# TensorE and VectorE evaluate the branch on the edge types amid the second half, in a graph attention layer

**Profiler page.** How to read it: one execution, slowest core, us unless ns; L and a number is a source line. 1 busy time by engine, 2 the same in 40 slices (tenths; PEclk the granted TensorE clock), 3 DMA queues, 4 the chain that set the end, 5 groups by cost and what they waited for, 6 DMA issues and landing times.

```text
span 71.5 us, 1159 instructions; the slowest of 8 cores (70.0 to 71.5 us)
## 1 busy us (share of the span) xinstructions
PE 61.7 (86%) x401; PEld 57.4 (80%) x401; DVE 43.1 (60%) x121; ACT 31.1 (43%) x64; POOL 29.1 (41%) x41
## 2 busy tenths in 40 slices
PE   4977999999999999969999999999999999990000
PEld 4957999999978889739889999989999999980000
DVE  1003164594499842999559419439797696998500
ACT  5242840690696009330463368420703379347000
POOL 5350464354049991893009920000007380266400
PEclk9999999988888888999999999999999999999955
DMA  0998998999999810000000000000000000714550
GB/s 0 238 139 256 306 253 276 328 362 305 351 314 289 307 82 0 0 5 0 0 0 0 9 0 0 0 0 0 5 0 9 0 0 0 277 62 168 202 181 13
DMA packets 4390, 8.47 MB, mean 118 GB/s; under 512 B 605, under 2 KB 3358, under 8 KB 4382
## 3 DMA queue, kind: packets, MB, share of 16 engines
q1 hardware_dynamic: 4382, 8.36, 38.0%
HBM read 6.79 MB, written 1.57 MB: 117 GB/s over the span
## 4 chain that ended last, share of the span: by engine, by line
PE 76%; DMA 5%; POOL 3%; issue 3%; ACT 3%; DVE 2%; SPq 1%; POOLq 0%
PE col_ps L912 7%; PE row_ps L791 6%; PE row_ps L792 6%; PE row_ps L793 6%; DMA xT_sb<-in_xT_dram 5%; PE att_ps L892 5%; PE col_ps L791 4%; PE row_ps L810 4%; PE col_ps L792 4%; PE col_ps L793 4%; PE row_ps L814 4%; PE row_ps L818 4%; PE row_ps L856 3%; PE row_ps L860 3%; PE row_ps L855 3%
## 5 line engine op out<-in xcount | busy, mean ns | idle before, releaser
L373 POOL TENSOR_TENSOR rstd<-var_eps,minus_half 128x1 f32<-128x1 f32 x8 | 4.6, 583 | 17.9 <-DVE var_eps L668 17.9
L356 POOL TENSOR_TENSOR xb<-xb,wo_b_sb 128x384 f32<-128x384 f32 x8 | 7.8, 1005 | 6.7 <-DVE attn L588 4.8
L509 DVE TENSOR_TENSOR xT_lo<-xT_sb,xT_hi 128x512 fp32r<-128x512 f32 x3 | 2.2, 729 | 7.6 <-ACT xT_hi L407 7.6
L912 PE MATMUL col_ps<-attnT,y_sb 128*128 128x128 f32 x48 | 5.7, 275 | 0.0
L912 PEld LDWEIGHTS col_ps<-attnT,y_sb 128*128 128x128 f32 x48 | 5.6, 192 | 0.0
L653 DVE TENSOR_TENSOR res<-row_ps,xb 128x384 f32<-128x384 f32 x8 | 4.4, 554 | 1.9 <-PE row_ps L793 1.1
L450 ACT ACTIVATE h_sb<-col_ps,gcn_b_sb 128x512 f32<-128x512 f32 x6 | 4.1, 688 | 3.1 <-PE col_ps L912 3.1
L434 ACT ACTIVATE expd<-masked,neg_max 128x64 f32<-128x64 f32 x8 | 2.7, 338 | 6.1 <-DVE neg_max L577 6.1
L348 POOL TENSOR_TENSOR xT_lo<-xT_sb,xT_hi 128x512 fp32r<-128x512 f32 x3 | 3.8, 1294 | 3.7 <-ACT xT_hi L420 3.7
L401 ACT ACTIVATE y_sb<-row_ps 128x384 f32<-128x384 f32 (+1 forms) x8 | 3.7, 487 | 3.4 <-PE row_ps L793 3.4
L459 ACT ACTIVATE normed<-res,shift,rstd 128x384 f32<-128x384 f32 x6 | 4.0, 701 | 2.5 <-POOL shift L378 2.5
(11 more groups left out here) (122 smaller groups left out, 171.6 us busy)
## 6 DMA issues: line engine op xcount, KB each, us to landing
xb<-in_xn_dram SPq DMA_DIRECT2D x2, 768.0 KB, 12.4
out_dram<-normed SPq DMA_DIRECT2D x8, 192.0 KB, 2.1
xT_sb<-in_xT_dram SPq DMA_DIRECT2D x3, 256.0 KB, 5.9
xT_sb<-in_xT_dram SPq DMA_DIRECT2D x1, 768.0 KB, 9.2
gcn_sb<-in_gcn_w_dram SPq DMA_DIRECT2D x3, 192.0 KB, 5.5
w2T_sb<-in_w21T_dram SPq DMA_DIRECT2D x3, 192.0 KB, 7.9
w1T_sb<-in_w21T_dram SPq DMA_DIRECT2D x3, 192.0 KB, 7.9
normed<-in_w2n_dram SPq DMA_DIRECT2D x1, 576.0 KB, 7.9
```

What stands on the lines that cost most here:

```text
L356: nc.gpsimd.tensor_tensor(xb[g][:, t, :], xb[g][:, t, :], wo_b_sb[:], ALU.add).then_inc(xb_ready, 1)
L373: nc.gpsimd.tensor_tensor(rstd[:, t:t + 1], var_eps[:, t:t + 1], minus_half[:, t:t + 1], ALU.pow).then_inc(rstd_ready, 1)
L912: mm = nc.tensor.matmul(col_ps[:, c, o], y_sb[g][:, t, c * P:(c + 1) * P], attnT[:, o], start=True, stop=True)
```

**Starting point.**

| | before |
|---|---|
| measured time, median of 3 | 74.24 us (74.12 to 74.59) |
| the profiled execution, its slowest core: span | 71.5 us |
| spans of the 8 cores | 70.0 to 71.5 us |
| busy TensorE, matmuls | 61.7 us (86%), 401 |
| busy VectorE | 43.1 us (60%), 121 |
| busy ScalarE | 31.1 us (43%), 64 |
| busy GpSimd | 29.1 us (41%), 41 |
| instruction transfers in the DMA queues | 5 in q8, 3 in q14 |

**Computes.**

```python
def _L0_gnn_ref(h, dep_type_matrix, dep_emb_table, W1_w, W1_b, W2_w, W2_b, gcn_w, gcn_b, Wo_w, Wo_b):
    adj = dep_type_matrix != 0
    dep_emb = dep_emb_table[dep_type_matrix]
    hi_t = jnp.einsum('bid,de->bie', h, W1_w[:HID])[:, :, None, :] + jnp.einsum('bijd,de->bije', dep_emb, W1_w[HID:]) + W1_b
    hj_t = jnp.einsum('bjd,de->bje', h, W2_w[:HID])[:, None, :, :] + jnp.einsum('bijd,de->bije', dep_emb, W2_w[HID:]) + W2_b
    relevance = jnp.sum(hi_t * hj_t, axis=-1)
    A = jax.nn.softmax(jnp.where(adj, relevance, NEG), axis=2)
    h_syn = jax.nn.relu(jnp.einsum('bij,bjd->bid', A, h) @ gcn_w + gcn_b)
    return h_syn @ Wo_w + Wo_b

x = _layernorm(x + _L0_gnn_ref(x, adj, ...), axis=-1)   # x (128, 64, 384), adj (128, 64, 64) of 0 and 1
```

**Change tried.**

`type_flag` is written earlier. VectorE and TensorE read it amid the second half: VectorE after the third tile of group 0 is normalized, TensorE ahead of the last output tile of group 0. What was left of their fast program then stands in both arms of the branch, and the general program behind it in one arm. GpSimd, ScalarE and SyncE keep `typed_pass` at their ends.

```diff
+        def last_then_typed(eng, greatest, last_part, part):
+
+            with eng.If(greatest > 1):
+                last_part()
+
+                eng.wait_ge(stored, 16 * GROUPS * TILES)
+                part()
+            with eng.Else():
+                last_part()
+
...
             first_transpose()
+            dve.wait_ge(type_all_ready, 1)
+            nc.vector.tensor_copy(type_flag[:], type_all[:]).then_inc(type_flag_ready, 1)
             h_split(0)
             row_part(1)
             soft_part(1)
-
-            dve.wait_ge(type_all_ready, 1)
-            nc.vector.tensor_copy(type_flag[:], type_all[:]).then_inc(type_flag_ready, 1)
...
             attn_part(1)
-            for n in range(1, TILES):
+            for n in range(1, TILES - 1):
                 layer_norm(n)
-            h_split(1)
+            greatest = greatest_type(dve)
...
-            for n in range(TILES, GROUPS * TILES):
-                layer_norm(n)
-            aggregate(n)
-            variance(n)
-            last_norm(n - 1)
-            last_norm(n)
+            def last_part():
+                layer_norm(TILES - 1)
+                h_split(1)
+                for n in range(TILES, GROUPS * TILES):
+                    layer_norm(n)
+                aggregate(n)
+                variance(n)
+                last_norm(n - 1)
+                last_norm(n)
...
-            typed_pass(dve, greatest_type(dve), part)
+            last_then_typed(dve, greatest, last_part, part)
...
             transpose_part(1)
+            greatest = greatest_type(pe)
             out_tile(0, TILES - 1)
-            h_part(1)
-            out_by_chunk(1, (0, 1))
-            for t in range(2, TILES):
-                out_by_chunk(1, (t,))
+
+            def last_part():
+                h_part(1)
+                out_by_chunk(1, (0, 1))
+                for t in range(2, TILES):
+                    out_by_chunk(1, (t,))
...
-            typed_pass(pe, greatest_type(pe), part)
+            last_then_typed(pe, greatest, last_part, part)
```

**After the run.** The edit cost 1.6% of the run time.

| | before | after |
|---|---|---|
| time | 74.18 us, median of 4 (74.0 to 74.59) | 75.41 us (the profiled execution) and 75.47 us |
| ratio after / before | | 1.0164, 95% interval 1.010 to 1.0228 |
| span of the slowest core | 71.5 us | 73.1 us |
| idle ahead of the h products, 8 cores | 0 | 1.62 to 2.21 us, median 1.84 |
| the 24 h products on the chain | 2.68 us on all 8 | 2.92 us on seven, 4.54 us on one |

The kernel became slower by 1.6%, about 1.2 us. Both terms of the prediction are in the table: a stop in the middle and a shorter end. A third is there too, on one core.

The account below looks back on a forecast made before the run. The prediction took TensorE to bound the kernel from 50 us on. It summed 74.24 us + 1.7 us for TensorE's stop - 1.6 us for the earlier end to 74.3 us, with a range of 72.9 to 75.9 us.

Parts of the forecast that it names:

- Both terms of the prediction: Ahead of the h products a TensorE stop adds 1.7 us; after the last normalization the end comes 1.6 us sooner.
- TensorE stops for 1.7 us in the middle: Ahead of the 24 h products: fetching the jump's target stops TensorE on the path for an estimated 1.7 us.
- Nothing else follows from the stop: From the h products on: the sum adds 1.7 us for TensorE's stop and no further cost behind it.
- The end comes 1.6 us sooner: After the last normalization: if two instruction packets held up the last store and pass earlier, the end comes 1.6 us sooner.
- VectorE's stop is covered: Amid the second half: VectorE stops together with TensorE, mostly covered by TensorE's stop, so nothing is added.
- The strongest way to the other side: Fetches at the end remain while TensorE stops for 1.7 us: 75.9 us; chance 0.36 for slower by over 1%.

**Why the prediction was right in its range and wrong in its middle.**

**The main cause.** The kernel became 1.6% slower because TensorE, at the jump to the far arm, stood still for 1.62 to 2.21 us on the path to the end (median 1.84 us), then needed 2.92 us for the 24 h products in place of 2.68 us, and on one core, the slowest, 4.54 us at half the granted clock. Against this the end, from the last normalization to the end of the span, became 1.64 us shorter (3.99 to 2.35 us, medians). In the experiments, where the kernel before took 73.66 us, it took 75.33 and 75.68 us with TensorE's branch alone moved to the middle, 73.28 us with VectorE's alone, and with both moved, but the arms in the other order so that no jump is taken there, 72.78 us with no stop at all.

**TensorE stops for 1.7 us in the middle.** Right in kind, and in size nearly: 1.84 us at the median. That the jump to the far arm stops TensorE, and not the load of the flag and the test, is shown by the kernel with the arms in the other order. That it waits for instructions is shown by the packet of TensorE's instruction queue at this place: it starts 0.3 to 1.0 us before the stop and takes 0.88 to 1.39 us, and on all 16 cores of the two kernels that stop TensorE goes on 1.59 to 1.68 us after its end, though the stops differ by 0.6 us. What passes in these 1.6 us no view shows. The estimate was 0.8 us for a packet (its row, over a view of 4.4 us and not 3.9 us, gives 0.9 us) and 0.9 us for the way to and from memory, and that came from no row. Packet and delay are 2.5 to 3.1 us together, and the stop is shorter only because the packet begins before TensorE has run out of work; so the nearness of 1.7 us is in part luck. The Trainium skill, "Runtime: NRT & Kernel Launch", section "Instruction fetch mechanics", says that a taken branch to a target outside the window of pages that is held forces a fetch by DMA before execution can go on; the traces agree, with 1.62 to 2.21 us on TensorE for it and 0 where the arm follows the test.

**Nothing else follows from the stop.** This is the step that failed: the sum had only the stop. After it the products start anew, at a cost of 0.24 us on every core: in before they overlap the matmul ahead of them by 0.16 us, which is lost after a stop, and from their own start they take 2.92 us in place of 2.84 us. And on one core of eight TensorE's granted clock, 1.00 before the stop, was 0.50 from about 57 to past 60 us, which brought the same products to 4.54 us, 1.62 us above the 2.92 us of its neighbours. A core that had stood for 2.08 us kept its 1.00, so the length of the stop alone doesn't decide. Since the slowest core is the metric, one core is enough. Without that core the median terms sum to 1.84 + 0.24 - 1.64 = +0.44 us, near the forecast; with it the longest span grew by 1.6 us, and the measured time by 1.2 us. The traced execution has one core of 73.1 us at a mean granted clock of 0.921; the other that enters the ratio has no trace, but one such core too, 73.2 us at 0.919, and none of its others is above 72.1 us. The half clock was seen in the profiled executions of the two kernels that stop, on one core of each, and in none of the six others, where all eight cores have 2.68 us. That the stop brings the clock down is inferred from this; why on one core and not on its neighbours stays open.

**The end comes 1.6 us sooner.** The size was right, 1.64 us, the reason half wrong. The prediction put the late store down to the instruction packets of both engines and named TensorE's own jump as off the path. TensorE's work was indeed over early, but a later packet of its queue was not out of the way: with VectorE's branch moved alone, and so only TensorE's 16 KB packet in the last stores, the end stayed at 3.86 to 4.86 us; with TensorE's moved alone it fell to 2.33 us at the median although VectorE's packet still passed at the end, after the stores. With VectorE's alone moved the span ends 2.19 to 2.24 us behind the end of TensorE's packet on six cores, 2.72 us on two. The packet acts in two ways: where it starts after the last store is issued, that store lands late; where it is already under way, SyncE's issue of the store is long (1.1 to 2.2 us in place of 0.33 us, on five cores of the two traces of before). Nor is it the packet that the jump at the end waits for. In before, one passes at 62.4 to 65.1 us, and TensorE's drain, the first instruction behind the jump, comes 1.46 to 1.53 us after its end on all eight cores (at 66.3 us on the slowest); the late packet starts after that drain, on the slowest core at 67.9 us. That it carries the following page of instructions is argued, not shown. VectorE has no packet between its last normalization and its drain (68.5 us on the slowest core), only one after it. That one DMA engine is held by TensorE's packet and its share of the stores comes late is read from the remaining rate, 10 to 31 GB/s against about 360 of all sixteen, and not shown packet by packet. The 1.6 us itself was the length of two packets, and only one of them mattered; in the experiments the end was 4.44 us with only VectorE's branch moved and 2.33 us with no general program on either engine, 2.1 us less. So the size that fitted here is in part luck.

**VectorE's stop is covered.** Right. On the slowest core its residual began 0.40 us after the matmul it reads, where in before it was 0.03 us, and it then waited 3.20 us for the relu, so the delay had room; with its branch alone moved the kernel didn't become slower.

**The strongest way to the other side.** It was named as TensorE's stop with the fetches still at the end, 75.9 us. The packets did leave the end; the loss came by the longer h products, 0.24 us on every core and 1.86 us on the slowest, instead. So it is in part luck that 75.4 us lies in the range: the upper bound of 75.9 us stood for a case that did not occur.

**What to carry to other kernels.**

Count a taken jump to a far arm as a stall of a busy TensorE of some 2 us (here 1.62 to 2.21 us), and put the arm that usually runs directly behind the test; here the branch then stopped TensorE on none of the eight cores. A jump at the end of an engine that is long idle isn't free either, if an instruction packet goes through the DMA engines while the last stores do: the same kernel without the jumps of TensorE and VectorE was 2.65 us faster. And when a stall is put into TensorE's stream, look at every core's granted clock behind it, not only at the stall.

**What the runs showed of the hardware that was not expected.**

- A single instruction packet of 16 KB in the stretch of the last stores goes with an end of 3.8 to 5.0 us in before and 3.61 to 4.16 us with the arms in the other order; with the change and without the jumps it is 2.26 to 2.43 us on all cores. With TensorE's branch alone moved, one core had the packet among its stores, and an end of 2.86 us against 2.26 to 2.41 us on the others.
- From the end of its instruction packet TensorE takes 1.59 to 1.68 us to its first matmul after the far jump, on all 16 cores traced.
- A packet of TensorE's queue (q8) has 16,384 bytes, one of VectorE's (q14) 8,192 bytes.
- After TensorE stood for 2.01 us on one core and 2.11 us on another, the h products ran at 4.54 us in place of 2.92 us; after 2.08 us and 2.21 us on others they did not.
- In the kernels where TensorE takes no jump at its end (the change, TensorE's branch alone moved, no general program) its drain at the end of the program is recorded with 3.31 us, against 0.04 to 0.07 us in before. It was off the path, since it began at 59.1 to 64.6 us.
